# Laying the first step of the FFN part's layers into the last tile of the second attention

## The chip, the cores and the metric

The kernel runs on the 8 cores of one Trainium2 chip. Each core has five engines with queues of their own, each of which works strictly in its own order: TensorE (PE), VectorE (DVE), ScalarE (ACT), GpSimd (POOL) and SyncE (SP, which here only starts transfers). They meet through semaphores. The metric is the device time of the slowest core in microseconds (us). Before the change it is 1035.65 us, the median of 3 runs (1034.83 to 1036.93).

There are two programs, chosen at run time by a number that each core reads. A batch entry (4 of them, 1024 tokens each) takes a pair of cores: the even core ("part 0") delivers tokens 0 to 639, the odd core ("part 1") the other three tiles of 128 tokens. No core waits for another.

## The reference, cut to what matters

```python
x  = L0_attn_x                                   # (4, 1024, 128)
xn = layernorm(x)
x  = x + attn0(xn) + ffn0(xn)                    # softmax attention; quantized linear layer
xn = layernorm(x)
x  = x + attn1(xn) + layers(xn)

def attn1(x):                                    # gated linear recurrence, 16 heads of 64
    q, k, v = silu(x @ Wq), silu(x @ Wk), silu(x @ Wv)
    q, k = l2norm(q), l2norm(k)
    g, beta = sigmoid(x @ Wf - dt_bias), sigmoid(x @ Wb)
    # per step: o_t = (q_t . state) * g_t ; state = A * state + beta_t * k_t v_t^T
    o = o * rsqrt(mean(o * o) + eps) * norm_w * sigmoid(x @ Wg + bg)
    return o @ Wo                                # "output products"

def layers(x):                                   # L1_ffn: 6 layers
    for i in range(6):
        q, k, v = split(shift_tokens(x) @ Wqkv[i])
        q, k = rotary(l2norm(q) * qs), rotary(l2norm(k) * ks)
        x = local_attention(q, k, v) @ Wo[i] + x # windows of 32 tokens
        h = layernorm(shift_tokens(x)) @ W1[i] + b1
        x = (a * gelu(gate)) @ W2[i] + b2 + x    # a, gate = split(h)
    return x
```

`attn1` and `layers` both read the same `xn`; neither needs the other's result. They are only added at the end.

## The kernel before, in words

The work of a core goes through three phases in the order of the text: the first attention with its linear layer, the second attention (`attn1`, functions `l1_act`, `l1_pe`, `l1_dve`, `l1_pool`), and the layers (`ffn_sp`, `ffn_pool`, `ffn_act`, `ffn_pe`, `ffn_dve`). Every order is written out by hand; there is no scheduler.

The second attention goes over tiles of 128 tokens, part 0 over five with outputs, part 1 over five that only add to the state and three with outputs. For the last of them (m = outs-1), DVE makes the masked weights `Wd` (L1333), PE the outputs in the bank pair `PA` (L1104, L1107, between them the output products of the tile before, L1138), DVE multiplies by the gate, `o1` (L1342), takes the mean square of ACT's `sqo` (L1352) and its inverse root by a chain of small operations, and scales `og` (L1356). PE then turns `og` (`turn_o`, L1086), ACT copies it to `oT`, PE multiplies by `wo` (L1138, 16 matmul instructions), and DVE adds the result to `X` (`add_y`, L1296), which counts up `y_kept`.

The layers are cut into steps, one for a layer and a tile. A step's parts are spread over loop rounds n: in round n an engine does some work of step n+2 (projections, rotary multiplication, sums of squares, first guess of the roots), some of n+1 (refined roots, scaling, turning, scores), some of n and before. The two parts have different orders, `first_part(n)` for part 0 and `second_part(n)` for part 1. Rounds start at n = -4; round -2 is the first that does something: step 0 up to its roots. Its work on DVE is: `tables` (four products of rotary tables with scales, L1978), `rotate_q` and `rotate_k` (L1988, L1989, from the projections in `PR`), sums (L2005), floor, shift and guess of the roots (L2022, L130, L134). On PE it is the projections of q and k (L1744) and in part 1 the first half of v; on ACT the squares (L1578). POOL then adds the rotated halves (L1497) and refines the roots (`refine`, L1512 to L1521); this stands in its round -1 in part 1, and half of it in -2 in part 0. `rotate_k` of the second half (part 1) stands in round -1 on DVE, ahead of the scaling of q; in part 0 the scaling of k (L2042) stands first in round -1. Before any of it, `kT` is cleared, half by POOL (L1483) and half by DVE (L1970).

All five engines of the layers' phase start, before, with a wait for `y_kept` of the last tile, because the layers' tiles lie in SBUF and in PSUM banks where the second attention's tiles lay:

```python
dve.wait_ge(l1["y_kept"], len(plan.outs))
dve.memset(kT[0:D1, 1], 0.0).then_inc(s["zeroed_too"], 1)
```

Of the kernel before, what the change touches and what calls it, by code (L numbers as in the profile page):

```python
# [65 lines left out]
class Plan:  # L66
# [4 lines left out]
    def __init__(self, first, states, outs):  # L71
        self.queries, self.first, self.states, self.outs = outs[-1] + 1, first, states, outs
        self.steps = []
        for l in range(DEPTH):
# [807 lines left out]
def l1_attn_phase(nc, io, keep):  # L882
# [3 lines left out]
    with ExitStack() as ctx:  # L886
# [5 lines left out]
        nw = keep["nw"]  # L892
        qs, ks, vs = sb("qs1", [P, INNER]), sb("ks1", [P, INNER]), sb("vs1", [P, INNER])
        fs, twoG = sb("fs1", [P, INNER]), sb("gs1", [P, 2, INNER])
        sqa, sqb, sqo = (sb(n, [P, INNER]) for n in ("sqa1", "sqb1", "sqo1"))
        bt, bv = sb("bt1", [P, NT, HEADS]), sb("bv1", [P, NT, HEADS])
# [3 lines left out]
        qT, kT, qdT = sb("qT1", [P, NCH, P]), sb("kT1", [P, NCH, P]), sb("qdT1", [P, NCH, P])  # L900
        vp, kp = sb("vp1", [P, INNER]), sb("kp1", [P, INNER])
        Wd = sb("Wd1", [P, 2, NCH, P])

        St, StA = sb("St", [P, NCH, P]), sb("StA", [P, NCH, D1])
        diagonal = [(slice(a * D1, a * D1 + D1), St[a * D1:a * D1 + D1, :, a * D1:a * D1 + D1]) for a in range(2)]
        zeros = sb("zeros1", [1, 512], BF16)
# [3 lines left out]

        PA, PB = ps("PA1", [P, 2, 512]), ps("PB1", [P, 2, 512])
# [55 lines left out]
        def l1_act(act, plan):  # L967
            l0_act = keep["l0_act"]
            def follow(plan):
# [79 lines left out]
                for m in range(outs):  # L1049
# [10 lines left out]
                keep_turned(outs - 1, oT, PA, "o_turned", "oT_kept")  # L1060

            follow(plan)

        def l1_pe(pe, plan):
# [4 lines left out]
            def follow(plan):  # L1069
# [135 lines left out]
                for m in range(outs):  # L1205
# [40 lines left out]
        def l1_dve(dve, plan):  # L1246
# [3 lines left out]
            def follow(plan):  # L1250
# [72 lines left out]
                for m in range(outs):  # L1323
# [12 lines left out]
                    if ahead:  # L1336
# [3 lines left out]
                        norms(n + 1)  # L1340
                    dve.wait_ge(s["o_ready"], m + 1)
# [14 lines left out]
                    dve.tensor_tensor(heads(og[:]), heads(og[:]), wide(ro[:]), ALU.mult).then_inc(s["o2_ready"], 1)  # L1356
                add_y(outs - 1)
# [6 lines left out]
def l1_ffn_phase(nc, io, keep):  # L1364
# [7 lines left out]
    with ExitStack() as ctx:  # L1372
# [3 lines left out]

        tab = {k: sb("t_" + k, [P, OWN, D1]) for k in rot}
        qc, kc = sb("qc", [P, INNER]), sb("kc", [P, INNER])
        t2q, t2k = sb("t2q", [P, INNER]), sb("t2k", [P, INNER])
        sqa, sqb = sb("sqa", [P, INNER]), sb("sqb", [P, INNER])  # L1380

# [3 lines left out]
        qT = sb("qT", [P, NCH, P])  # L1385

        kT = sb("kT", [P, 2, NCH, WINDOW + OWN * P])
        V = sb("V", [P, 2, 2, NCH, D1])

        V2 = sb("V2", [P, 2, WINS, 2, NCH, D1])  # L1390
        mx, den, rden = (sb(n, [P, HEADS]) for n in ("mx", "den", "rden"))
        E = sb("E", [P, INNER])
        TP = sb("TP", [P, NCH, P])
        on, oT = sb("on", [P, INNER]), sb("oT", [P, NCH, P])
# [4 lines left out]
        PS, PR = ps("PS", [P, 2, 512]), ps("PR", [P, 2, 512])  # L1399
        PO, PT1, PM, PF = ps("PO", [P, 512]), ps("PT1", [P, 512]), ps("PM", [P, 512]), ps("PF", [P, 512])  # L1400
# [43 lines left out]
        def ffn_sp(sp, plan):  # L1444
            def follow(plan):
# [118 lines left out]
        def ffn_act(act, plan):  # L1564
            act.wait_ge(consts, FFN_IN)

            def follow(plan):
                steps, N, real, whole, i = view(plan)
                at = counting(plan)
                act.wait_ge(l1["y_kept"], len(plan.outs))  # L1570
# [141 lines left out]
                for n in range(-4, N + 6):  # L1712
                    (second_part if plan.first else first_part)(n)

            follow(plan)
# [718 lines left out]
```

## Time and profile before

| | before |
|---|---|
| median of 3 runs | 1035.65 us (1034.83 to 1036.93) |
| profiled execution, its time | 1037.05 us |
| span of its slowest core (core 7) | 1035.2 us |
| spans of the 8 cores | 1028.2 to 1035.2 us |
| busy share PE / DVE / ACT / POOL | 81% / 81% / 59% / 35% |

The span runs from a core's first instruction to its last; the execution's time is 1.85 us longer. Busy shares are means over three phases with different limits. A timeline row gives the start, the length, engine, line of the kernel and the operation as output<-inputs, and in square brackets how long the engine had been idle before it and what ended that. Several instructions of one kind in a row are merged to one row ("x4"). A projection of 512 columns counts as two instructions ("x2"), as does an output product; a turn counts as one.

### The profile page before, as it was taken

The numbers are of one execution on the slowest core, as the hardware profiler recorded it, in microseconds if no ns is written. First come the engines' busy times: TensorE is split into PE (matmuls) and PEld (weight loads), VectorE is DVE, ScalarE is ACT, GpSimd is POOL, SyncE is SP. The second block draws the span as 40 slices with busy tenths as digits, with TensorE's granted clock in tenths as the row PEclk, the third lists the DMA queues.
The fourth block names the chain that finished last, engine by engine and source line by source line (L and its number), as shares of the span: only waits on it lengthen the run. The fifth ranks groups of instructions, "written<-read, shape, count | busy, mean of one in ns | idle before, by whom it ended". The sixth has DMA issues, their size and how long they took to land.

```text
span 1035.2 us, 24868 instructions; the slowest of 8 cores (1028.2 to 1035.2 us)
## 1 busy us (share of the span) xinstructions
PE 840.2 (81%) x9828; PEld 564.2 (55%) x9828; DVE 842.9 (81%) x1791; ACT 611.0 (59%) x1118; POOL 359.6 (35%) x610
## 2 busy tenths in 40 slices
PE   1578877777888888468989998778899899989984
PEld 0224655555664566335656666555666566656663
DVE  3898898988727687568999998788999999989962
ACT  1575767777874653034666666556566666657651
POOL 6248830000003321263434443343444344434420
PEclk9999999999999999678999999999999999999995
DMA  5500000000000000111221153024213511522110
GB/s 160 168 0 1 2 3 3 3 2 2 3 2 1 2 1 31 71 41 42 64 61 42 42 149 77 2 87 118 62 42 106 120 42 42 149 64 55 42 43 8
DMA packets 35242, 50.63 MB, mean 49 GB/s; under 512 B 6960, under 2 KB 19502, under 8 KB 34350
## 3 DMA queue, kind: packets, MB, share of 16 engines
q1 hardware_dynamic: 28358, 38.46, 14.5%
q10 hardware_dynamic: 6760, 10.48, 3.2%
q8 instruction: 81, 1.33, 0.6%
q14 instruction: 43, 0.35, 0.1%
HBM read 21.45 MB, written 0.20 MB: 21 GB/s over the span
## 4 chain that ended last, share of the span: by engine, by line
DVE 44%; PE 26%; issue 11%; ACT 9%; POOL 7%; SPq 1%; DMA 1%; DVEq 0%; POOLq 0%; ACTq 0%
DVE mxh L802 7%; PE pO L626 4%; PE pS L601 3%; DVE ss L2005 3%; DVE qc L1988 3%; ACT sqb L1578 3%; DVE kc L2042 3%; ACT sqa L1578 3%; PE PF L1859 3%; DVE qc L2037 2%; DVE H L2087 2%; DVE t2k L1989 2%; PE PR L1744 2%; DVE XA L2097 2%; DVE kc L1988 2%
## 5 line engine op out<-in xcount | busy, mean ns | idle before, releaser
L1744 PE MATMUL PR<-Wqkv,XA 128*128 128x512 f32 x320 | 177.6, 639 | 39.1 <-ACT sqa L1578 21.0
L802 DVE TENSOR_REDUCE mxh<-pS 128x1 f32<-128x512 f32 x256 | 159.2, 683 | 18.0 <-PE pS L601 17.0
L508 ACT ACTIVATE PT<-pE 128x512 f32<-128x512 f32 x256 | 135.5, 607 | 35.6 <-PE pE L614 34.4
L1497 POOL TENSOR_TENSOR qc<-qc,t2q 128x512 f32<-128x512 f32 x52 | 65.1, 1273 | 172.2 <-DVE t2q L1989 172.1
L1497 POOL TENSOR_TENSOR kc<-kc,t2k 128x512 f32<-128x512 f32 x54 | 91.6, 1717 | 71.1 <-DVE t2k L1989 71.1
L614 PE MATMUL pE<-qTe,kT 64*128 64x128 bf16 x1024 | 83.7, 224 | 7.6 <-ACT PT L508 7.1
L1744 PEld LDWEIGHTS PR<-Wqkv,XA 128*128 128x128 f32 x320 | 50.6, 199 | 58.3 <-issue 54.3
L1598 ACT ACTIVATE qT<-PS 128x512 f32<-128x512 f32 x52 | 31.1, 598 | 74.0 <-PE PS L1760 74.0
L626 PE MATMUL pO<-PT,Vaug 128*9 128x128 f32 x2048 | 69.3, 278 | 0.0
L1608 ACT ACTIVATE kT<-PS 64x512 f32<-64x512 f32 x108 | 63.9, 592 | 7.4 <-PE PS L1760 4.6
L614 PEld LDWEIGHTS pE<-qTe,kT 64*128 64x128 bf16 x1024 | 57.2, 97 | 15.0 <-ACT PT L508 12.3
L405 POOL COPY XA<-XN 64x128 f32<-64x128 f32 x10 | 2.9, 287 | 172.3 <-ACT XN L497 172.0
L601 PE MATMUL pS<-kT,qTm 64*128 64x512 bf16 x128 | 48.4, 440 | 17.1 <-DVE mxh L802 16.0
L601 PE MATMUL pS<-kT,Ktok 64*128 64x512 bf16 x128 | 45.0, 420 | 18.2 <-DVE mxh L802 18.1
L1815 PE MATMUL PO<-V,TP 128*32 128x128 f32 x1664 | 57.1, 278 | 2.2 <-issue 1.5
L1618 ACT ACTIVATE E<-E 128x512 f32<-128x512 f32 x52 | 32.9, 632 | 41.4 <-DVE E L2058 41.4
L1786 PE MATMUL PS<-kT,qT 128*32 128x128 f32 x1664 | 56.2, 276 | 0.0
L1786 PEld LDWEIGHTS PS<-kT,qT 128*32 128x32 f32 x1664 | 42.2, 109 | 24.7 <-issue 24.7
L626 PEld LDWEIGHTS pO<-PT,Vaug 128*9 128x9 f32 x2048 | 50.6, 92 | 8.0 <-issue 1.7
L1826 PE MATMUL PM<-oT,Wo 128*128 128x128 f32 x416 | 53.3, 281 | 1.5 <-DVE xm L2018 0.8
L1826 PEld LDWEIGHTS PM<-oT,Wo 128*128 128x128 f32 x416 | 48.4, 191 | 6.7 <-issue 4.8
L1841 PEld LDWEIGHTS PF<-xnT,W 128*128 128x128 f32 (+1 forms) x312 | 39.8, 185 | 22.1 <-ACT G L1634 15.2
(300 smaller groups left out, 2038.6 us busy)
## 6 DMA issues: line engine op xcount, KB each, us to landing
V<-V SPq DMA_DIRECT2D x156, 128.0 KB, 2.4
V<-V SPq DMA_DIRECT2D x104, 64.0 KB, 2.1
Wqkv<-in_L_ffn_Wqkv ACTq DMA_DIRECT2D x4, 1536.0 KB, 7.1
Wqkv<-in_L_ffn_Wqkv SPq DMA_DIRECT2D x2, 1536.0 KB, 7.4
Wo<-in_L_ffn_Wo ACTq DMA_DIRECT2D x4, 512.0 KB, 10.3
W<-in_L_ffn_W ACTq DMA_DIRECT2D x4, 341.0 KB
Wo<-in_L_ffn_Wo SPq DMA_DIRECT2D x2, 512.0 KB, 8.7
W<-in_L_ffn_W SPq DMA_DIRECT2D x2, 341.0 KB
```

What stands on the lines that cost most here:

```text
L508: act.activation(PT[:, (n * HEADS + h) % RING, 4 * part:4 * part + 4], pE[:, e % BANKS], ACT.Exp, scale=SCALE0).then_inc(s["exp_done"], 1)
L601: pe.matmul(pS[:, j % BANKS, :], twoQ[n % 2][r, h // 2, :], kT[r, h // 2, a * 512:a * 512 + 512], start=True, stop=True).then_inc(s["s_rea ...
L614: mm = pe.matmul(pE[:, e % BANKS, j % 4, :], kT[r, h // 2, j * P:j * P + P], qTe[r, h // 2, :], start=True, stop=True)
L626: mm = pe.matmul(pO[r:r + D0 + 1, q, :], Vaug[:, j, h, :], PT[:, (n * HEADS + h) % RING, j, :], start=(j == 0), stop=(j == NT - 1), skip_g ...
L802: dve.tensor_reduce(mxh[:, h, a:a + 1], pS[:, j % BANKS, :], AX_X, ALU.max).then_inc(s["max_done"], 1)
L1497: ins = pool.tensor_tensor(dst, dst, halves(t2[:])[:, :, e, :], ALU.add)
L1578: act.activation(bank(dst, h), PR[:, h, :], ACT.Square).then_inc(s[done], 1)
L1608: ins = act.activation(kT[r, a, 4 * h:4 * h + 4, WINDOW + P * u:WINDOW + P * u + P], chunks(PS[r, h, :]), ACT.Copy)
L1744: pe.matmul(PR[:, h, :], tile(XA, n), Wqkv[:, l % 2, c:c + 512], start=True, stop=True)\
L1786: mm = pe.matmul(PS[r:r + WINDOW, g, (c % 4) * P:(c % 4) * P + P], qT[:, c, r:r + WINDOW], kT[:, :, c, k:k + D1], start=False, stop=(c % 4 ...
L1815: mm = pe.matmul(PO[r:r + WINDOW, (c % 4) * P:(c % 4) * P + P], TP[:, c, r:r + WINDOW], V2[:, i[n] % 2, w, :, c, :], start=True, stop=True ...
L1826: mm = pe.matmul(yA, Wo[:, steps[n][0] % 2, c, :], oT[:, c, :], start=(c == 0), stop=(c == NCH - 1))
```

## The change

Step 0 of the layers up to its roots (round -2) is issued by PE, ACT and DVE inside the second attention's last tile. Each engine's layer program is now handed back as a function `layers(first, last)`; the second attention calls `layers(-4, -1)` (rounds -4 to -2) in its last tile, and the rest, `layers(-1)`, follows it. A second call, `layers(-1, plan.joint)`, does nothing, since `joint` is -1 in both plans, so the output products of the last tile come next in both parts.

- DVE: `layers(-4, -1)` stands behind the last `Wd` and ahead of `o1`. The clearing of half of `kT` goes behind the tables in the same place.
- PE: it stands behind the last tile's outputs and ahead of `turn_o(outs - 1)`. The rest waits for `y_kept`.
- ACT: it stands ahead of the wait for `o1`.
- POOL: the waits for `y_kept` at the start become waits for earlier events (`w_ready`, `g_ready`, `gw_ready`); only the clearing of `V2` (`clear_v2`) waits for `y_kept` now. SP waits for `y_kept` before it copies V.
- In `second_part` DVE's second wait for roots (`roots_done(n + 3)`) stays only where `whole(n - 1)` holds.
- Tiles are placed anew so that what step 0 writes lies in memory that is free by then: `on`, the tables, `qc`, `kc`, `t2q` and the small ones where `XN` and `W5` lay, `t2k`, `sqa`, `sqb`, `qT`, `V`, `E`, `TP` behind the end of the second attention's tiles. `PR` takes the banks of `PB`, `PS` those of `PC`, `PO` and `PT1` those of `PA`, `PM` and `PF` those of `PD`.

```diff
@@ l1_act @@
+                    if m + 1 == outs:
+                        layers(-4, -1)
                     act.wait_ge(s["o1_ready"], m + 1)
...
                 keep_turned(outs - 1, oT, PA, "o_turned", "oT_kept")
+                layers(-1, plan.joint)
@@ l1_pe @@
+
+                pe.wait_ge(s["g_kept"], 2 * outs)
+                layers(-4, -1)
                 turn_o(outs - 1)
+                layers(-1, plan.joint)
                 pe.wait_ge(s["oT_kept"], outs)
@@ l1_dve @@
                         sums(n + 1)
                         norms(n + 1)
+                    else:
+                        layers(-4, -1)
                     dve.wait_ge(s["o_ready"], m + 1)
@@ ffn_sp @@
                     if n == 0:
                         sp.wait_ge(s["zeroed"], 1)
+                        sp.wait_ge(l1["y_kept"], len(plan.outs))
@@ ffn_pool @@
-                pool.wait_ge(l1["y_kept"], len(plan.outs))
+
+                pool.wait_ge(l1["w_ready"], 2 * len(plan.outs))
+                pool.wait_ge(l1["g_ready"], 2 * len(plan.outs))
+                pool.wait_ge(l1["gw_ready"], len(plan.outs))
...
                     pool.wait_ge(s["k_summed"], 1)
+                    pool.wait_ge(l1["y_kept"], len(plan.outs))
@@ ffn_act @@
-                act.wait_ge(l1["y_kept"], len(plan.outs))
@@ ffn_pe @@
-                pe.wait_ge(l1["y_kept"], len(plan.outs))
-                pe.wait_ge(l1["o1_ready"], len(plan.outs))
-                pe.wait_ge(l0["xa_set"], 2 * OWN)
...
+                def layers(first, last=N + 6):
+                    if first == -4:
+                        pe.wait_ge(l0["xa_set"], 2 * OWN)
+                    if last > first == plan.joint:
+                        pe.wait_ge(l1["y_kept"], len(plan.outs))
+                    for n in range(first, last):
+                        (second_part if plan.first else first_part)(n)
@@ ffn_dve @@
-                dve.wait_ge(l1["y_kept"], len(plan.outs))
-                dve.memset(kT[0:D1, 1], 0.0).then_inc(s["zeroed_too"], 1)
...
                     ch.after()
+                    if n == 0:
+                        dve.memset(kT[0:D1, 1], 0.0).then_inc(s["zeroed_too"], 1)
...
-                    if real(n + 2) or whole(n - 1):
+                    if whole(n - 1):
                         roots_done(n + 2 + 1)
...
+                def layers(first, last=N + 6):
+                    if first == -4:
+                        dve.wait_ge(l1["g_ready"], 2 * len(plan.outs))
```

DVE's order in part 1, from the last `Wd` of the second attention, before:

```order
2019 L1333 TENSOR_TENSOR Wd<-PD,Wqkv 128x512
2020 L1342 TENSOR_TENSOR o<-PA,fs 128x1024
2021 L1296 TENSOR_TENSOR X<-PD,X 128x128
2022 L1350 TENSOR_TENSOR og<-o,gs 128x1024
2023 L1352 TENSOR_REDUCE so<-sqo 128x16
```

and after the change, first behind the last `Wd`, then (six rows on) at the end of the inserted piece:

```order
2019 L1346 TENSOR_TENSOR Wd<-PD,Wqkv 128x512
2020 L2009 TENSOR_TENSOR t_cos_q<-cos_q,qk_scales 128x320
2021 L2009 TENSOR_TENSOR t_sin_q<-sin_q,qk_scales 128x320
2022 L2009 TENSOR_TENSOR t_cos_k<-cos_k,qk_scales 128x320
2023 L2009 TENSOR_TENSOR t_sin_k<-sin_k,qk_scales 128x320
2024 L2012 MEMSET kT 64x5376
2025 L2021 TENSOR_TENSOR qc<-PR,t_cos_q 128x512
```

```order
2031 L2038 TENSOR_REDUCE ss<-sqa 128x16
2032 L2038 TENSOR_REDUCE ss<-sqb 128x16
2033 L2055 TENSOR_SCALAR ss<-ss 128x32
2034 L132 TENSOR_SCALAR rr<-ss 128x32
2035 L136 TENSOR_SCALAR rr<-rr 128x32
2036 L1357 TENSOR_TENSOR o<-PA,fs 128x1024
```

The gated output `o` stands behind 16 instructions of step 0 that stood behind the last `X` before. At the end of the second attention, before:

```order
2036 L1296 TENSOR_TENSOR X<-PD,X 128x128
2037 L1970 MEMSET kT 64x5376
2038 L1978 TENSOR_TENSOR t_cos_q<-cos_q,qk_scales 128x320
2039 L1978 TENSOR_TENSOR t_sin_q<-sin_q,qk_scales 128x320
2040 L1978 TENSOR_TENSOR t_cos_k<-cos_k,qk_scales 128x320
2041 L1978 TENSOR_TENSOR t_sin_k<-sin_k,qk_scales 128x320
2042 L1988 TENSOR_TENSOR qc<-PR,t_cos_q 128x512
```

and after the change:

```order
2051 L1371 TENSOR_TENSOR og<-og,ro 128x1024
2052 L1309 TENSOR_TENSOR X<-PD,X 128x128
2053 L2021 TENSOR_TENSOR kc<-PR,t_cos_k 128x512
2054 L2022 TENSOR_TENSOR t2k<-PR,t_sin_k 128x512
2055 L2070 TENSOR_TENSOR qc<-qc,rr 128x1024
```

Behind `X` comes at once the work of round -1: the second half of k, then the scaling of q.

PE's order in part 1 at the same place, before (`PA` turns the output, `PD` takes the output products, `PR` the projections of the layers):

```order
2176 L1107 MATMUL PA<-vp,Wd 128x64 x2
2177 L1138 MATMUL PD<-wo,oT 128x128
2178 L1086 MATMUL PA<-ident,og 128x128 x8
2179 L1138 MATMUL PD<-wo,oT 128x128 x8
2180 L1744 MATMUL PR<-Wqkv,XA 128x512 x6
2181 L1760 MATMUL PS<-ident,qc 128x128 x4
```

and after the change:

```order
2177 L1116 MATMUL PA<-vp,Wd 128x64 x2
2178 L1147 MATMUL PD<-wo,oT 128x128
2179 L1768 MATMUL PR<-Wqkv,XA 128x512 x5
2180 L1095 MATMUL PA<-ident,og 128x128 x8
2181 L1147 MATMUL PD<-wo,oT 128x128 x8
2182 L1768 MATMUL PR<-Wqkv,XA 128x512
```

Five of the six projections ahead of the first turn of `qc` (both halves of q and k, the first of v) now stand ahead of `turn_o`; the sixth stays behind the output products. In part 0 it is four ahead and the two halves of v behind.

## Rows read from the trace of the kernel before

**Rows 1.** Per core: span, mean granted clock of TensorE.

```profile
core 6: 1032.3 us, clock 0.959
core 7: 1035.2 us, clock 0.958
```

**Rows 2.** Page, part 4: the chain that ended last, by engine.

```profile
DVE 44%; PE 26%; issue 11%; ACT 9%; POOL 7%; SPq 1%; DMA 1%; DVEq 0%; POOLq 0%; ACTq 0%
```

**Rows 3.** Timeline of core 7, VectorE: start, length (us), line, output<-inputs, idle before.

```profile
409.88 0.68 DVE L1333 TENSOR_TENSOR Wd<-PD,Wqkv 128x512 f32<-128x512 f32 x1
416.55 1.22 DVE L1342 TENSOR_TENSOR o<-PA,fs 128x1024 f32<-128x1024 f32 x1 [5.98 <-PE PA L1107]
430.74 0.29 DVE L1296 TENSOR_TENSOR X<-PD,X 128x128 f32<-128x128 f32 x1 [6.96 <-PE PD L1138]
432.28 4.54 DVE L1970 MEMSET kT<- 64x5376 f32 x1 [1.25 <-issue]
436.74 0.42 DVE L1978 TENSOR_TENSOR t_cos_q<-cos_q,qk_scales 128x320 f32<-128x320 f32 x1
438.39 0.69 DVE L1988 TENSOR_TENSOR qc<-PR,t_cos_q 128x512 f32<-128x512 f32 x1
446.83 0.18 DVE L134 TENSOR_SCALAR rr<-rr 128x32 int32<-128x32 int32 x1
450.38 0.69 DVE L1988 TENSOR_TENSOR kc<-PR,t_cos_k 128x512 f32<-128x512 f32 x1 [3.37 <-POOLq L1522]
```

**Rows 4.** Timeline of core 7, TensorE, same columns.

```profile
423.84 1.97 PE L1086 MATMUL PA<-ident,og 128*128 128x128 f32 x8 [7.12 <-DVE og L1356]
426.92 3.79 PE L1138 MATMUL PD<-wo,oT 128*128 128x128 f32 x16 [1.11 <-ACT oT L981]
431.13 2.71 PE L1744 MATMUL PR<-Wqkv,XA 128*128 128x512 f32 x4 [0.43 <-issue]
```

**Rows 5.** Timeline of core 7, GpSimd.

```profile
431.09 0.95 POOL L1481 MEMSET V<- 32x1024 f32 x1 [29.26 <-DVE X L1296]
432.09 4.58 POOL L1483 MEMSET kT<- 64x5376 f32 x1
455.29 7.37 POOL L1531 MEMSET V<- 64x2048 f32 x4
462.75 2.49 POOL L1497 TENSOR_TENSOR qc<-qc,t2q 128x512 f32<-128x512 f32 x2
```

**Rows 6.** Timeline of core 7, VectorE, at two other places.

```profile
307.23 0.91 DVE L1257 MEMSET St<- 128x1024 f32 x1 [0.16 <-issue]
464.00 1.27 DVE L2022 TENSOR_SCALAR ss<-ss 128x32 f32<-128x32 f32 x1
```

**Rows 7.** Timeline of core 6, VectorE.

```profile
355.54 1.22 DVE L1342 TENSOR_TENSOR o<-PA,fs 128x1024 f32<-128x1024 f32 x1 [6.16 <-PE PA L1107]
369.73 0.29 DVE L1296 TENSOR_TENSOR X<-PD,X 128x128 f32<-128x128 f32 x1 [6.96 <-PE PD L1138]
377.39 0.69 DVE L1988 TENSOR_TENSOR qc<-PR,t_cos_q 128x512 f32<-128x512 f32 x1
391.36 1.23 DVE L2042 TENSOR_TENSOR kc<-kc,rr 128x1024 f32<-128x1024 f32 x1 [3.37 <-POOLq L1522]
```

**Rows 8.** Timeline of core 6, TensorE.

```profile
370.12 2.33 PE L1744 MATMUL PR<-Wqkv,XA 128*128 128x512 f32 x4 [0.43 <-issue]
384.38 3.74 PE L1744 MATMUL PR<-Wqkv,XA 128*128 128x512 f32 x4 [1.22 <-ACT sqb L1578]
392.64 1.97 PE L1760 MATMUL PS<-ident,kc 128*128 128x128 f32 x8 [4.53 <-DVE kc L2042]
```

**Rows 9.** Core 7 in stretches of 4 us: busy us by engine, granted clock, DMA.

```profile
420.00:424.00 4.00, 0.16 (x1) 0.17 (x2) 3.37 (x13) 0.00 (x0) 0.00 (x0) 0.50 0.00 0
432.00:436.00 4.00, 1.84 (x4) 0.53 (x2) 3.72 (x1) 0.00 (x0) 3.94 (x2) 0.92 0.00 0
468.00:472.00 4.00, 4.00 (x36) 2.38 (x37) 3.16 (x6) 1.12 (x2) 1.24 (x4) 0.50 0.02 4
```

More of the change, by code:

```diff
@@ L73, in __init__ @@
         self.steps = []
+        self.joint = -1
         for l in range(DEPTH):
@@ L965, in l1_pool, with l1_act @@
             follow(plan)
-        def l1_act(act, plan):
+        def l1_act(act, plan, layers):
             l0_act = keep["l0_act"]
@@ L1060, in follow, with l1_pe @@
                 keep_turned(outs - 1, oT, PA, "o_turned", "oT_kept")
+                layers(-1, plan.joint)
             follow(plan)
-        def l1_pe(pe, plan):
+        def l1_pe(pe, plan, layers):
             l0_pe = keep["l0_pe"]
@@ L1244, in l1_pe, with l1_dve @@
             follow(plan)
-        def l1_dve(dve, plan):
+        def l1_dve(dve, plan, layers):
             l0_dve = keep["l0_dve"]
@@ L1356, in follow @@
                     dve.tensor_tensor(heads(og[:]), heads(og[:]), wide(ro[:]), ALU.mult).then_inc(s["o2_ready"], 1)
+                layers(-1, plan.joint)
                 add_y(outs - 1)
@@ L1397, in l1_ffn_phase @@
         G, H = sb("G", [P, 3, P]), sb("H", [P, 3, P])
-        PS, PR = ps("PS", [P, 2, 512]), ps("PR", [P, 2, 512])
-        PO, PT1, PM, PF = ps("PO", [P, 512]), ps("PT1", [P, 512]), ps("PM", [P, 512]), ps("PF", [P, 512])
+        sb("gap", [P, keep["l1_end"] - nc.sbuf_base], mybir.dt.uint8)
+        t2k = sb("t2k", [P, INNER])
+        sqa, sqb = sb("sqa", [P, INNER]), sb("sqb", [P, INNER])
+        qT = sb("qT", [P, NCH, P])
+        V = sb("V", [P, 2, 2, NCH, D1])
+        E = sb("E", [P, INNER])
+        TP = sb("TP", [P, NCH, P])
+        PO, PT1 = ps("PO", [P, 512]), ps("PT1", [P, 512])
+        PR, PS = ps("PR", [P, 2, 512]), ps("PS", [P, 2, 512])
+        PM, PF = ps("PM", [P, 512]), ps("PF", [P, 512])
         heads = lambda t: t.rearrange("p (h d) -> p h d", d=D1)
@@ L1710, in second_part @@
                         weights(n - 1)
-                for n in range(-4, N + 6):
-                    (second_part if plan.first else first_part)(n)
-            follow(plan)
+                def layers(first, last=N + 6):
+                    for n in range(first, last):
+                        (second_part if plan.first else first_part)(n)
+                return layers
+            return follow(plan)
         def ffn_pe(pe, plan):
@@ L1956, in second_part @@
                         project_v(n + 2, 0)
-                for n in range(-4, N + 6):
-                    (second_part if plan.first else first_part)(n)
-            follow(plan)
+                def layers(first, last=N + 6):
[3 more added lines that the diff above has]
+                        pe.wait_ge(l1["y_kept"], len(plan.outs))
+                    for n in range(first, last):
+                        (second_part if plan.first else first_part)(n)
+                return layers
+            return follow(plan)
         def ffn_dve(dve, plan):
@@ L2194, in second_part, with layers @@
                         invert(n + 1)
-                for n in range(-4, N + 6):
-                    (second_part if plan.first else first_part)(n)
-            follow(plan)
+                def layers(first, last=N + 6):
+                    if first == -4:
+                        dve.wait_ge(l1["g_ready"], 2 * len(plan.outs))
+                    for n in range(first, last):
+                        (second_part if plan.first else first_part)(n)
+                return layers
+            return follow(plan)
         return {"sp": ffn_sp, "pool": ffn_pool, "act": ffn_act, "pe": ffn_pe, "dve": ffn_dve}
@@ L2207, in store_phase @@
         sem = lambda n: ctx.enter_context(nc.semaphore(n))
+        ctx.enter_context(nc.psum_tensor("other", [P, 2, 512], F32))
         turned = ctx.enter_context(nc.psum_tensor("turned", [P, 2, 2, 512], F32))
@@ L2324, in program @@
                 l0["act"](act, plan)
-                l1["act"](act, plan)
-                ffn["act"](act, plan)
+                layers = ffn["act"](act, plan)
+                l1["act"](act, plan, layers)
+                layers(plan.joint)
             by_plan(act, keep, program)
@@ L2333, in program @@
                 l0["pe"](pe, plan)
-                l1["pe"](pe, plan)
-                ffn["pe"](pe, plan)
+                layers = ffn["pe"](pe, plan)
+                l1["pe"](pe, plan, layers)
+                layers(plan.joint)
                 store["pe"](pe, plan)
@@ L2343, in program @@
                 l0["dve"](dve, plan)
-                l1["dve"](dve, plan)
-                ffn["dve"](dve, plan)
+                layers = ffn["dve"](dve, plan)
+                l1["dve"](dve, plan, layers)
+                layers(plan.joint)
                 store["dve"](dve, plan)
```

35 lines of the change are left out of this document (17 added, 18 removed).

## The prediction

> **What bounds the kernel now.** I read the spans of the cores first, since the slowest core is the time. Core 7 is the slowest with 1035.2 us, core 6 is the slowest even one with 1032.3 [rows 1]. The odd cores run the program with three output tiles, the even ones that with five, so both must be followed. A gain in one program alone would be worth at most 2.9 us, the distance between them. Next comes the chain that ended last: DVE has 44% of it, PE 26% and 11% is issue [rows 2]. No engine is full; the end is set by a chain that passes from one engine to the next. So the time falls by what a link of that chain gives up, and the place to look is the seam between the second attention and the layers. There I read the timelines engine by engine.
>
> On core 7 DVE finishes the last Wd at 410.56 (409.88 + 0.68), then waits 5.98 us for PE's outputs until 416.55. The last X starts at 430.74, after 6.96 us of waiting. Then kT is cleared (432.28, 4.54 us), the tables follow (436.74), the first rotation of step 0 starts at 438.39, its last guess of roots at 446.83. It waits 3.37 us for POOL's refinement and starts the second half of k at 450.38 [rows 3]. PE has its own holes: 7.12 us before it turns the output at 423.84, 1.11 us before the products at 426.92 [rows 4]. The reader should see two serial chains, each full of waits, one behind the other: the attention's tail (416.55 to 431.03) and step 0 up to its refined roots (432.28 to 450.38).
>
> **The seam before, cut into terms (part 1, core 7).** From the start of o at 416.55 to the second half of k at 450.38 it is 33.83 us [rows 3]:
> - tail, o to the end of X: 430.74 + 0.29 - 416.55 = 14.48
> - gap before the clearing: 1.25 (the row's bracket)
> - clearing and tables: 438.39 - 432.28 = 6.11
> - step 0, first rotation to the end of the guess: 446.83 + 0.18 - 438.39 = 8.62
> - wait for the refinement: 3.37
>
> **After, part by part.** Clearing and tables are issued behind the last Wd, at 410.56. They are the same instructions, 6.11 us, and end at 416.7; the cover is the 5.98 us in which DVE waited, so at most 0.1 us sticks out. Were that cover gone, all 6.11 would be paid again. POOL's own clearing (0.95 and 4.58 us [rows 5]) moves to the same time and ends near 416.3; it is needed only when kT is filled, long after.
>
> The first rotation now waits for a projection, which PE issues behind the outputs, at about 416.5. The before trace has four such instructions (two projections) in 2.71 us with the clock at 0.92 in that stretch [rows 4, 9] and in 3.74 us on core 6 at half clock [rows 8]; one projection is then 0.9 to 1.9 us. PE comes from dense work here, so I take 1.0: rotation starts at 417.5. The squares and rotations that alternate between ACT and DVE are the same, so step 0 takes its 8.62 us and ends at 426.1. All of the attention's tail is behind it in DVE's queue: o starts at 426.1 instead of 416.55, 9.6 us later, and turn_o, oT, the products and X all wait for it. The tail itself is a chain of its own instructions, 14.48 us, during which PE is as idle as before and as slow (1.97 us for 8 turns, 3.79 for 16 products [rows 4], clock 0.50 [rows 9]). X ends at 440.6.
>
> What is late next? POOL adds q and refines the roots between 421 and 430, within the tail, so the 3.37 us of waiting go. The second half of k (projected by about 423) is rotated right behind X. The 1.25 us gap stood in front of a memset and a wait; behind X now stands an operation whose input is there. I take 0 and keep 1.25 as its bound. The same point is thus reached at 440.6 against 450.38 before:
> 0.95 + 8.62 + 14.48 = 24.05 instead of 33.83, a gain of 9.8 us.
> The terms that vanish from the path are 1.25 + 6.11 + 3.37 = 10.73; the new one is the wait for the projection, 0.95.
>
> Part 0 (core 6). The same sum: o at 355.54, X ends at 370.02, the first rotation at 377.39, k scaled from 391.36 [rows 7], turned from 392.64 [rows 8]. Here the two halves of v come behind X: before they lay hidden at 384.38 (3.74 us), now PE must do them between y_kept and the turn of k, in 2.33 (the row at 370.12, likewise behind the products) to 3.74 us, while the scaling of k takes only 1.23. Step 0's part of the chain is 377.39 to 391.36 less the 3.37 of waiting, 10.6 us. So the turn starts 0.95 + 10.6 + 14.48 + 0.4 + 2.33 = 28.8 us after 355.54, at 384.3 instead of 392.64: 8.3 us earlier, with the slower v 6.9. Some of the 10.6 was PE's half clock, which the earlier place has less of; I estimate 9 in all. As core 6 has 2.9 us in hand, the odd cores still set the end.
>
> Everything else. The moved tiles and banks change no shape and no count. The transfers for V wait for y_kept, which now comes 9.6 us later (440.6), but V's first copies need step 0's v, which ACT takes at about the same time. POOL's clearing of V2 (7.37 us at 455.29 [rows 5]) still stands behind the sums of step 0 and would start near 445.5; it moves with the rest. The dropped wait for roots in part 1 guards nothing that round -1 doesn't wait for itself. What follows step 0 has no outside anchor, so it should keep the gain to the end.
>
> **The sum.** Against its own profiled time of 1037.05 (span 1035.2 and 1.85 around it): 1037.05 - 9.8 = 1027.25. The median of the runs shown is 1.4 lower, 1035.65 - 9.8 = 1025.85. I take 1025.9. Bounds of the unknown: the projection at half clock costs 0.9 more, the gap 1.25 more, small stalls of DVE beside POOL's refinement up to 1 us: 7 us of gain, 1028.8. On the other side PE enters round -1 warm: up to 2 us more (below), 1023.8.
>
> **A rule weighed.** DVE's memset took 4.54 us while POOL's of the same size ran beside it for 4.58 [rows 3, 5]. Elsewhere, with nothing on POOL, DVE cleared 1024 elements in 0.91 us [rows 6], 0.89 ns each against 0.84 ns here, so neither slowed the other. The Trainium skill ("SBUF — State Buffer", "SBUF: two separate sides") says that DVE in a two-port mode and POOL take a shared port by an exclusive lock, and whichever comes second stands still until the first instruction ends. By that rule DVE's clearing would wait for POOL's, which starts first in the new order too. On the two memsets the trace disagrees; on small operations it agrees: a 0.18 us operation took 1.27 us beside POOL's addition [rows 6, 5].
>
> **Rivals.**
> A. DVE's clearing is held up by POOL's. In the new order the tables are between, so DVE meets POOL's large memset in mid-run: it would start at 416.3 and end at 420.8, the rotation is 3.3 us late, and the gain is 6.5: 1029.2. For it speaks the stretched operation, against it the pair of memsets. 0.11.
> B. More than the sum: PE stays at full clock where it was at half before. From 468 to 472 PE was busy 4.00 us at clock 0.50 [rows 9], turning, projecting and weighting values on the chain; at full clock 2 us of it go: 1023.9. For it: the new order leaves PE less idle between X and these steps. Against: what made it slow there is a hole inside step 1's softmax, which stays. 0.15.
> C. The gain isn't kept in one program. If something that I don't see holds part 0 (v behind X, then V2's clearing), its cores still end at 1032.3: the time falls by 2.9 to 1032.7. Against it: 8.3 us are counted there from rows. 0.07. That nothing at all changes, because the tail's 9.6 us of delay return elsewhere, I give 0.03, at 1035.6.
> D. Slower. PE's clock: if the holes around X leave PE at 1.2 GHz for long, each us of its work on the chain costs another. PE is 26% of the chain [rows 2]; the gain of 9.8 is eaten when 9.8 / 0.26 = 38 us more than before run at half clock, and 45 us would make it 1035.65 + 1.9 = 1037.6. Before, PE was back at 0.92 within 432 to 436 right behind the products [rows 9], which speaks against it. 0.03.
>
> **How the numbers follow.** The forecast has 0.61, A 0.11, B 0.15, C 0.07, no change 0.03, D 0.03. A measurement of this kernel can tell about 0.2% (2.1 us) from no change. Forecast, A, B and C are all faster by more: 0.94; within: 0.03; slower: 0.03. The range goes from beyond B (1022.5) to beyond A (1030.3) and leaves C and what lies behind it out.
>
> **What would show it.** Right: on the odd cores clearing and tables stand in DVE's wait ahead of o; o about 9.6 us later than 416.55; X ends near 440.6; no wait on the refinement behind X; the second half of k near 440.7; on the even cores the turn of k near 384 with two projections right before it. A would show as a memset on DVE of 8 us or one that starts at POOL's end; B as clock 1.00 from 455 to 465 on; C as one program whose spans don't move; D as clock 0.50 over tens of us behind X. Step 0 taking far more than 8.6 us under the attention would break the sum first.

## The result, and the profile after

The median of the changed kernel is 1025.76 us (4 runs, 1024.11 to 1029.38); the kernel before, on the same chip, has 1036.29 (4 runs, 1034.83 to 1040.27). The ratio is 0.989, with a 95% interval of 0.9865 to 0.9915: 10.5 us less, where 9.8 were forecast. The forecast time was 1025.9. The profiled execution took 1024.11 us, the span of its slowest core 1022.3.

The page's chain of waits and the spans of the same two cores as in [rows 1, 2]:

```profile
DVE 46%; PE 26%; issue 10%; ACT 9%; POOL 7%; DMA 1%; SPq 1%; DVEq 0%; POOLq 0%; ACTq 0%
core 6: 1018.5 us, clock 0.966
core 7: 1022.3 us, clock 0.966
```

The split between engines is nearly the same, so the chain of the whole span doesn't tell where the time went. The timeline of the seam does. Core 7, VectorE (start, length, line, output<-inputs, idle before):

```profile
406.69 0.68 DVE L1346 TENSOR_TENSOR Wd<-PD,Wqkv 128x512 f32<-128x512 f32 x1
407.29 0.48 DVE L2009 TENSOR_TENSOR t_cos_q<-cos_q,qk_scales 128x320 f32<-128x320 f32 x1
...
410.15 4.54 DVE L2012 MEMSET kT<- 64x5376 f32 x1 [1.18 <-issue]
414.62 0.62 DVE L2021 TENSOR_TENSOR qc<-PR,t_cos_q 128x512 f32<-128x512 f32 x1
...
422.37 0.18 DVE L136 TENSOR_SCALAR rr<-rr 128x32 int32<-128x32 int32 x1
422.46 1.22 DVE L1357 TENSOR_TENSOR o<-PA,fs 128x1024 f32<-128x1024 f32 x1
...
436.71 0.29 DVE L1309 TENSOR_TENSOR X<-PD,X 128x128 f32<-128x128 f32 x1 [6.96 <-PE PD L1147]
436.92 0.68 DVE L2021 TENSOR_TENSOR kc<-PR,t_cos_k 128x512 f32<-128x512 f32 x1
437.51 0.68 DVE L2022 TENSOR_TENSOR t2k<-PR,t_sin_k 128x512 f32<-128x512 f32 x1
438.11 1.22 DVE L2070 TENSOR_TENSOR qc<-qc,rr 128x1024 f32<-128x1024 f32 x1
```

Tables and clearing now stand where DVE waited 5.98 us [rows 3]. Step 0 follows, and `o` starts when it ends. Behind the last X the second half of k starts without a gap and without a wait. TensorE and GpSimd of the same core:

```profile
412.54 0.56 PE L1116 MATMUL PA<-vp,Wd 128*128 128x64 f32 x4
...
413.21 1.88 PE L1768 MATMUL PR<-Wqkv,XA 128*128 128x512 f32 x4
416.56 1.10 PE L1768 MATMUL PR<-Wqkv,XA 128*128 128x512 f32 x2 [1.47 <-ACT sqa L1602]
...
429.81 1.97 PE L1095 MATMUL PA<-ident,og 128*128 128x128 f32 x8 [8.51 <-DVE og L1371]
432.89 3.79 PE L1147 MATMUL PD<-wo,oT 128*128 128x128 f32 x16 [1.11 <-ACT oT L987]
```

```profile
408.44 4.58 POOL L1507 MEMSET kT<- 64x5376 f32 x1
...
426.55 0.25 POOL L1545 TENSOR_TENSOR rr<-tp,rr 128x32 f32<-128x32 f32 x1
```

The last outputs end at 413.10 (412.54 + 0.56). POOL has the refined roots at 426.80 (426.55 + 0.25), eleven us before the scaling of q at 438.11 uses them. TensorE turns and multiplies in the 1.97 and 3.79 us of [rows 4].

**A measure that doesn't scatter.** Spans mix the seam with what lies ahead of it. So for every core I take the seam from the end of the last outputs on PE to the same operation in both kernels: the scaling of q on the odd cores (L2037 before, L2070 after), the first turn of k on the even ones. On core 7 after it is 438.11 - 413.10 = 25.01 us. Before, these rows of core 7 (TensorE, then VectorE) give 451.59 - 416.44 = 35.15:

```profile
415.88 0.56 PE L1107 MATMUL PA<-vp,Wd 128*128 128x64 f32 x4
...
440.50 3.91 PE L1744 MATMUL PR<-Wqkv,XA 128*128 128x512 f32 x4 [6.66 <-ACT sqa L1578]
```

```profile
451.59 1.22 DVE L2037 TENSOR_TENSOR qc<-qc,rr 128x1024 f32<-128x1024 f32 x1
```

Over the cores:

| | odd seam, us | even seam, us | odd: scaling of q to the end |
|---|---|---|---|
| before | 34.8 to 35.15 | 37.2 | 582.0 to 584.4 |
| after | 24.9 to 25.0 | 26.5 to 27.1 | 583.5 to 584.4 |

The gain is 10.1 us on core 7 and on core 6 (37.20 - 27.07). Behind the seam the odd cores give back little of it: from the scaling of q to the end they need 583.9 us on average after, 583.3 before. The even cores gain a little more there: from the first turn of k to the end 639.7 to 641.4 us before, 637.6 to 638.8 after. Which step that comes from stays open. Core 7's span fell by 12.9: 3.3 lie ahead of the seam (outputs end at 413.10, not 416.44), 10.1 in it, and 0.6 come back behind it. I don't count the 3.3 as the change's, because where the outputs end differs from core to core and from run to run of one kernel. In one execution of a kernel with before's order (experiment 8) it is 411.72 on core 1 and 418.78 on core 3.

### The profile page after: what moved, and what is told of

The parts are those of the page before. It is cut to its first block, busy times and chain, and to the rows that moved or that the text cites. A ratio compares the mean times of both kernels' runs of the same rounds, so it can differ in the third digit from the quotient of the medians.

```text
span 1022.3 us, 24867 instructions; the slowest of 8 cores (1016.4 to 1022.3 us)
## 1 busy us (share of the span) xinstructions
PE 834.7 (82%) x9828; PEld 561.5 (55%) x9828; DVE 842.1 (82%) x1791; ACT 609.8 (60%) x1118; POOL 362.0 (35%) x610
## 4 chain that ended last, share of the span: by engine, by line
DVE 46%; PE 26%; issue 10%; ACT 9%; POOL 7%; DMA 1%; SPq 1%; DVEq 0%; POOLq 0%; ACTq 0%
DVE mxh L804 8%; PE pO L628 4%; PE pS L603 3%; DVE ss L2038 3%; DVE qc L2021 3%; ACT sqb L1602 3%; DVE kc L2075 3%; ACT sqa L1602 3%; PE PF L1885 3%; DVE t2k L2022 2%; DVE H L2120 2%; DVE qc L2070 2%; DVE XA L2130 2%; DVE kc L2021 2%; PE PR L1768 2%
## 5 line engine op out<-in xcount | busy, mean ns | idle before, releaser
L1768 PE MATMUL PR<-Wqkv,XA 128*128 128x512 f32 x320 | 173.8, 626 | 32.2 <-ACT sqa L1602 16.7
L1867 PE MATMUL PF<-xnT,W 128*128 128x128 f32 (+1 forms) x312 | 49.0, 296 | 4.1 <-ACT G L1658 2.4
```

The lines of the kernel that those rows point to most:

```text
L1768: pe.matmul(PR[:, h, :], tile(XA, n), Wqkv[:, l % 2, c:c + 512], start=True, stop=True)\
L1867: mm = pe.matmul(fwide[0:w, k, :], W1[:, steps[m][0] % 2, first + c:first + c + w], xnT[:], start=True, stop=True)
```

## The experiments

Ratios are to the kernel before on the same chip; experiments 1 to 4, 5 to 8, and 9 and 10 shared a chip each. The changed kernel itself ran beside 5 to 8 (as 5) and beside 9 (as 10), not beside 1 to 4. Its three ratios differ by up to 0.003, so differences of that size are read from the seams. Diffs are against the changed kernel unless said otherwise.

**1. After's memory and banks, before's order.** Does the placement alone do anything?

```diff
-                    if m + 1 == outs:
-                        layers(-4, -1)
...
-                layers(plan.joint)
+                dve.wait_ge(keep["l1"]["y_kept"], len(plan.outs))
+                layers(-4)
```

> The changed kernel's tiles and PSUM banks, with the order of the kernel before: step 0's round -2 is issued behind the last y_kept on PE, ACT and DVE, POOL's clearings too, and DVE has its second wait for roots back. Theory (the gain is made at the seam by the new order): same as the kernel before, ratio 1.000 +- 0.002; on odd cores 33.8 us from the start of o to the second half of k. Rival (part of the gain is made upstream, by the new places of the tiles: the last Wd of core 7 ended 3.2 us earlier, that of core 6 2.4 us earlier): 2 to 3 us faster than before, ratio 0.997 to 0.998, with the whole second attention moved forward on all cores.

Measured: 1.0023 (1.0006 to 1.0041); odd seams 34.6 to 35.1 us, even 36.9 to 37.15. The seams are before's, and so is the stretch behind them (583.4 to 583.8 on the odd cores). The new placement gives nothing by itself; the whole gain is the order's. The time is even 0.2% longer, with an interval just above 1; no seam shows it, and its cause stays open.

**2. The dropped wait for roots put back** (part 1, DVE).

```diff
-                    if whole(n - 1):
+                    if real(n + 2) or whole(n - 1):
                         roots_done(n + 2 + 1)
+                    if whole(n - 1):
```

> The changed kernel with one wait put back: in part 1 DVE waits at the end of round -2 for POOL's refined roots, as in the kernel before; the piece now stands ahead of o. Theory: this wait, which the prediction costed at nothing, is worth the full refinement here, since o stands behind it: o starts 3.4 us later or more (refinement of 3.4 to 4.2 us behind the guess), so odd cores end about 4 us later, even cores don't change, time about 1029.5 against 1025.8. Rival (it guards nothing that costs): same time as the changed kernel, 1025.8.

Measured: 0.9931 (0.9908 to 0.9954); odd seams 28.1 to 28.4, even 26.9 as in after. Core 7, VectorE:

```profile
420.16 0.18 DVE L136 TENSOR_SCALAR rr<-rr 128x32 int32<-128x32 int32 x1
423.72 1.22 DVE L1357 TENSOR_TENSOR o<-PA,fs 128x1024 f32<-128x1024 f32 x1 [3.37 <-POOLq L1546]
```

The wait that my prediction counted at nothing would stand at the end of round -2, with the whole tail queued behind it: DVE idles 3.37 us ahead of `o`. It costs 3.1 to 3.4 us of the odd cores' seam, a third of the gain.

**3. The refinement issued too late.** POOL refines the first half of the roots only behind `y_kept`, so that nothing hides it.

```diff
+                    if k == 1:
+                        pool.wait_ge(l1["y_kept"], len(plan.outs))
```

> The changed kernel, but POOL's first refinement of the roots waits for the last y_kept, so that it stands behind X again as before the change, while clearing, tables and step 0's rotations stay under the attention. Theory by the timeline: in part 1 POOL then refines for 3.4 us behind X, of which the rotation of k's second half hides 1.2, and its additions of k follow: about 2.2 us later; in part 0 the two projections of v hide part: about 2 us later; time about 1028. By the prediction's sum, which counts the wait for the refinement with its full 3.37 us: 1029.1. Rival (what DVE waits for behind X is something else): no change.

Measured: 0.9927 (0.99 to 0.9954); odd seams 27.0 to 27.2 (2.1 longer), even 29.3 to 29.4 (2.7 longer on average). Core 7:

```profile
441.63 1.23 DVE L2072 TENSOR_TENSOR qc<-qc,rr 128x1024 f32<-128x1024 f32 x1 [2.24 <-POOLq L1548]
```

On the odd cores hiding the refinement is worth 2.1 us, not 3.37: 1.2 of its length lies beside the second half of k, which doesn't need it once the early wait is gone.

**4. Step 0 in the other wait.** Tables and clearing stay, but DVE's step 0 moves behind `og`, into the 6.96 us in which it waits for the output products. ACT's squares and PE's projections are laid among the turns and products.

```diff
@@ l1_pe @@
-                layers(-4, -1)
+                layers.project_q()
                 turn_o(outs - 1)
-                layers(-1, plan.joint)
+                layers.project_k()
@@ l1_dve @@
-                        layers(-4, -1)
+                        layers.tables()
...
-                layers(-1, plan.joint)
+                layers(-4, -1)
```

> The changed kernel with step 0 laid one hole further: only tables and the clearing of kT stand ahead of o; rotations, sums and the guess of the roots stand behind og's scaling, in DVE's 6.96 us of waiting for the output products. PE projects q ahead of turn_o, k between turn_o and the output products, v (part 1) behind them; ACT squares q ahead of the copy of oT and k behind it. Theory (at the seam two serial chains stand one behind the other and only holes hide work): o starts at once, about 9.3 us earlier than in the changed kernel; X moves from 24 to about 17 us behind the outputs (two projections of k, up to 3.7 us at half clock, are between turn and products); then 1.5 to 2 us of waiting for the refinement remain. 5 to 6 us faster than the changed kernel, about 1020. Rival (PE's clock and the alternation of PE, ACT and DVE eat it: the projections of k at 1.2 GHz delay the products and the roots come last): within 2 us of the changed kernel, 1024 to 1028.

Measured: 0.9859 (0.9839 to 0.9879); odd seams 20.1 to 20.4, even 22.5 to 22.6. The odd seams are 4.7 us shorter than after's, a little less than the 5 to 6 expected. By the ratios it is 3.2 us, but these are of different executions of before, and their intervals overlap. Core 7, VectorE:

```profile
409.98 4.54 DVE L2027 MEMSET kT<- 64x5376 f32 x1 [1.18 <-issue]
414.45 1.15 DVE L1357 TENSOR_TENSOR o<-PA,fs 128x1024 f32<-128x1024 f32 x1
...
421.52 0.68 DVE L2036 TENSOR_TENSOR qc<-PR,t_cos_q 128x512 f32<-128x512 f32 x1
...
429.91 0.28 DVE L1309 TENSOR_TENSOR X<-PD,X 128x128 f32<-128x128 f32 x1
...
433.37 1.22 DVE L2085 TENSOR_TENSOR qc<-qc,rr 128x1024 f32<-128x1024 f32 x1 [1.99 <-POOLq L1546]
```

The idle 6.96 us ahead of X is filled. Two waits are left: `o` starts 1.47 us behind the outputs (412.98), held by the clearing, and 1.99 us of refinement stick out again. About 1 us more goes behind the seam, where the odd cores need 585 us. In the windows (busy time of PE, PEld, DVE, ACT, POOL, then the granted clock, DMA share and GB/s), this kernel and then after:

```profile
432.00:436.00 4.00, 1.98 (x7) 1.25 (x6) 1.22 (x1) 0.80 (x2) 3.48 (x6) 0.60 0.17 42
436.00:440.00 4.00, 4.00 (x11) 1.91 (x10) 2.42 (x3) 1.56 (x4) 3.74 (x3) 0.55 0.70 177
```

```profile
436.00:440.00 4.00, 2.33 (x11) 1.29 (x10) 2.62 (x4) 0.52 (x1) 1.66 (x1) 0.92 0.00 0
440.00:444.00 4.00, 2.85 (x13) 1.26 (x11) 2.29 (x3) 1.27 (x3) 3.73 (x4) 1.00 0.41 101
```

Right behind the seam PE has the lower of its two clocks for most of 8 us here and the full one in after. That the 1 us is this clock's is likely, not shown.

**5. The changed kernel once more,** on the second chip.

> The changed kernel once more, on the chip of the three runs beside it. Theory: as the seam's 10 us say, ratio to the kernel before 0.989 to 0.991; from the end of the last outputs to the scaling of q 24.9 to 25.0 us on odd cores (before 35.0).

Measured: 0.9877 (0.9845 to 0.991), a little below the 0.989 to 0.991 expected; odd seams 24.5 to 24.9.

**6. Experiment 4, with POOL clearing DVE's half of `kT` too.** Against experiment 4:

```diff
@@ ffn_pool @@
+                pool.memset(kT[0:D1, 1], 0.0).then_inc(s["zeroed_too"], 1)
@@ ffn_dve @@
-                    if n == 0:
-                        dve.memset(kT[0:D1, 1], 0.0).then_inc(s["zeroed_too"], 1)
```

> The kernel of the experiment with step 0 in the wait for the products, with DVE's clearing of half of kT given to POOL. There o started 1.1 to 1.4 us behind the last outputs, since tables (2.0), a gap of 1.18 and the clearing (4.54) outlast DVE's wait for them. Theory: o starts 0.1 us behind the outputs again, all of the seam 1.1 to 1.3 us shorter: 19.0 us from outputs to the scaling of q on odd cores instead of 20.3, ratio about 0.985. Rival (POOL's clearing, now 11 us long, holds up its additions of q, or the shared port DVE's work): no gain or a loss up to 1 us.

Measured: 0.986 (0.9829 to 0.9891); odd seams 20.1 to 20.3, unchanged. `o` starts 0.1 us behind the outputs, as meant. But from `o` to the first rotation it is 8.1 to 8.4 us instead of 7.07, and one row of core 7 (VectorE) holds most of it:

```profile
420.45 1.14 DVE L1368 TENSOR_SCALAR so<-so 128x16 f32<-128x16 f32 x1
```

In experiment 4 the same operation took 0.17 us. POOL's second clearing ran from 416.99 to 421.56, and DVE's small operation ended at 421.59, with it. On core 1 it took 1.42 us, and ended with POOL's clearing as well (420.44, 420.41). What DVE gained by dropping the clearing it lost by standing beside it.

**7. q early.** POOL clears all. q is projected before PE turns the output of the second last tile, so DVE rotates and sums it in its wait for outputs; k is projected right behind the outputs and rotated behind `og`.

```diff
@@ l1_pe @@
+                    if not ahead:
+                        pe.wait_ge(s["g_kept"], 2 * outs)
+                        layers.project_q()
@@ ffn_dve @@
+                def begin():
+                    dve.wait_ge(l1["g_ready"], 2 * len(plan.outs))
+                    tables(0)
+                    rotate_q(0, 0)
+                    rotate_q(0, 1)
+                    norm_q(0)
```

> POOL clears all of kT; PE projects step 0's q before it turns the output of the tile before, so that in its 6 us wait for the last outputs DVE does the tables, both rotations of q and its sums; k is projected right behind the outputs, and its rotation, sums and the guess of the roots lie in the wait for the products. Theory (what counts is only how much of step 0 lies in waits of DVE): o at the outputs, the guess 3.5 to 5 us behind og instead of 8.5, the refinement under the products: 15.5 to 17 us from outputs to the scaling of q on odd cores (25.0 in the changed kernel), 8 us faster than the changed kernel, ratio 0.981 to 0.983. Rival (PE's idle stretches and half clock give back what the seam gains): ratio not below 0.985.

Measured: 0.9854 (0.9816 to 0.9893); odd seams 18.9 to 19.15, even 20.3. The seam is 1.2 us shorter than experiment 6's, and 2 us longer than the 15.5 to 17 expected. The ratio doesn't tell the two apart (0.986 there), and it misses the 0.981 to 0.983 expected. Core 7, POOL and then VectorE:

```profile
413.36 4.57 POOL L1515 MEMSET kT<- 64x5376 f32 x1
417.90 2.45 POOL L1524 TENSOR_TENSOR qc<-qc,t2q 128x512 f32<-128x512 f32 x2
```

```profile
414.68 1.22 DVE L1367 TENSOR_TENSOR og<-o,gs 128x1024 f32<-128x1024 f32 x1
...
417.06 0.90 DVE L1370 TENSOR_SCALAR so<-so 128x16 f32<-128x16 f32 x1
418.00 1.18 DVE L132 TENSOR_SCALAR ro<-so 128x16 int32<-128x16 int32 x1
419.22 1.17 DVE L136 TENSOR_SCALAR ro<-ro 128x16 int32<-128x16 int32 x1
```

Three operations of 0.17 us take 3.25: the first ends with POOL's clearing (417.93), the other two with each of its additions (about 419.1, and 420.35). That is 2.7 us on the chain.

**8. Before, without its second root wait** (the same wait as in 2, taken out of the kernel before).

```diff
-                    if real(n + 2) or whole(n - 1):
-                        roots_done(n + 2 + 1)
...
+                        roots_done(n + 2 + 1)
```

> The kernel before with one thing of the change: DVE's second wait for the refined roots is gone where nothing needs it (step 0, part 1), so that the second half of k is rotated while POOL refines. Theory: odd cores 1.2 us earlier at the scaling of q (33.8 instead of 35.0 us behind the outputs), even cores the same; ratio 0.999. Rival (POOL's refinement and DVE's rotation get in each other's way, or PE's clock): no change, 1.000.

Measured: 0.9987 (0.9966 to 1.0008), which tells nothing; odd seams 33.7 to 33.9, 1.2 us shorter than before's, which does. Even seams stay at 37.2. Core 7, VectorE:

```profile
444.89 0.18 DVE L134 TENSOR_SCALAR rr<-rr 128x32 int32<-128x32 int32 x1
444.98 0.69 DVE L1988 TENSOR_TENSOR kc<-PR,t_cos_k 128x512 f32<-128x512 f32 x1
...
448.44 1.23 DVE L2037 TENSOR_TENSOR qc<-qc,rr 128x1024 f32<-128x1024 f32 x1 [2.18 <-POOLq L1522]
```

The wait of 3.37 us [rows 3] splits into 1.2 that the dropped wait alone gives, by letting the rotation go first, and 2.2 of refinement proper, the same as the 2.24 of experiment 3.

**9. Experiment 7, with ACT clearing.** ScalarE writes zeros to the other half of `kT` behind its `sqo`. Against experiment 7:

```diff
+                    act.activation(kT[0:D1, 1].rearrange("p c t -> p (c t)"),
+                                   ident[0:D1, 0:1].broadcast_to([D1, NCH * (WINDOW + OWN * P)]), ACT.Copy, scale=0.0)\
+                       .then_inc(s["zeroed_too"], 1)
...
-                pool.memset(kT[0:D1, 1], 0.0).then_inc(s["zeroed_too"], 1)
```

> The kernel with step 0's q ahead of the last outputs, but the second half of kT is cleared by ACT (one copy scaled by 0 behind its square of o, where it was idle for 8.9 us) and not by POOL. With POOL's second clearing, three of DVE's small root operations took 0.90, 1.18 and 1.17 us instead of 0.17 beside POOL's additions of q, and from o to the end of og it was 9.9 us instead of 7.1. Theory (POOL's work beside DVE's small operations cost 2.8 us, since POOL's clearing pushed its additions to where these stand): with 4.6 us of POOL's work gone the additions lie beside o and og's product, small operations take 0.17 to 0.2 us, and the seam on odd cores falls from 19.1 to 16 to 16.5 us; 2.5 us faster than that kernel, ratio 0.981 to 0.984. Rival (DVE's small operations wait for something else, or ACT's clearing delays the copy of oT): 19 us again.

Measured: 0.9824 (0.9789 to 0.9858); odd seams 17.2 to 17.5, even 17.35. Core 7, ScalarE, POOL, VectorE:

```profile
411.55 4.67 ACT L1747 ACTIVATE kT<-ident 64x5376 f32<-64x5376 f32 x1
```

```profile
409.38 2.49 POOL L1525 TENSOR_TENSOR qc<-qc,t2q 128x512 f32<-128x512 f32 x2
```

```profile
410.67 2.29 DVE L1369 TENSOR_TENSOR og<-o,gs 128x1024 f32<-128x1024 f32 x1
...
414.12 0.17 DVE L1372 TENSOR_SCALAR so<-so 128x16 f32<-128x16 f32 x1
...
424.75 0.29 DVE L1313 TENSOR_TENSOR X<-PD,X 128x128 f32<-128x128 f32 x1 [2.82 <-PE PD L1149]
```

ACT had 7 us to spare there. The small operations are back at 0.17 us. POOL's addition, now earlier, meets `og` instead and holds it to 2.29 us, so the seam is 1 us longer than the 16 to 16.5 expected. This is the version with the shortest seams.

**10. The changed kernel a third time,** beside 9.

> The changed kernel beside it on the same chip: 24.9 us at the seam of odd cores, ratio 0.988 to 0.990.

Measured: 0.9909 (0.9882 to 0.9935), just above the 0.988 to 0.990 expected; odd seams 24.5 to 25.0. On that chip experiment 9 is 0.9909 - 0.9824 = 0.0085 below it, 8.8 us. The result and experiments 5 and 10 give the changed kernel 0.989, 0.9877 and 0.9909. That is 11.4, 12.8 and 9.4 us, on average 1.1 us more than the 10.1 of the seam, and each interval is some 5 us wide or more.

## Why the prediction came out, step by step

The sum went from the start of `o` (0.11 behind the outputs) to the second half of k. On after's core 7 that start would be 413.21.

| term, core 7 | forecast | measured after |
|---|---|---|
| wait for the first rotation | 0.95 | 414.62 - 413.21 = 1.41 |
| step 0, first rotation to guess, then `o` | 8.62 | 422.46 - 414.62 = 7.84 |
| tail, `o` to the end of X | 14.48 | 437.00 - 422.46 = 14.54 |
| gap behind X | 0 | -0.08 |
| sum | 24.05 | 23.71 |

**The tail** moved whole, to 0.06 us. **Clearing and tables** did go into the wait for the outputs, but the step "at most 0.1 sticks out" was mis-sized. I had cut the 1.25 us ahead of the clearing from it and let it vanish. The gap belongs to the memset and travels with it: 1.18 us "issue" ahead of it in the new place too. From the last Wd (407.37) to the clearing's end (414.69) it is 7.3 us, not 6.11, against 5.8 of cover (to 413.21). So the first rotation waits for the clearing, not for the projection (four instructions in 1.88 us, so the first pair done near 414.15).

**Step 0** is 0.7 us shorter than the term. PE now works there right behind the outputs, at a granted clock of 1.00 (412 to 420; before, from 440 to 444, it was 0.50). The pair of k's first projection took 1.10 us, where four such instructions took 3.91 at 440.50 before, and DVE no longer waits 0.37 for it. This is rival B in small, and at another place than I had it. It made up for the first miss; the two errors cancel to 0.3 us.

**The refinement.** The step whose reason failed is the sentence "the dropped wait for roots in part 1 guards nothing that round -1 doesn't wait for itself", costed at nothing. That it guards nothing is so. Its price isn't zero: it stands at the end of what is moved ahead of `o`, and kept there it would have brought the whole 3.37 us back (experiment 2). I gave all 3.37 to the refinement lying under the tail, which is worth only 2.1 to 2.2 of it once the wait is gone (experiments 3 and 8); the other 1.2 come from dropping the wait. The sum was right because the diff makes both edits; an engineer who took only the order from it would have got 6.7 us on the odd cores.

**Part 0.** The turn of k came 10.1 us earlier, not 8.3 (estimate 9). Core 6, VectorE and TensorE, to set beside [rows 7, 8]:

```profile
354.22 0.68 DVE L2021 TENSOR_TENSOR qc<-PR,t_cos_q 128x512 f32<-128x512 f32 x1
...
361.96 1.17 DVE L132 TENSOR_SCALAR rr<-ss 128x32 int32<-128x32 int32 x1
...
363.26 1.22 DVE L1357 TENSOR_TENSOR o<-PA,fs 128x1024 f32<-128x1024 f32 x1
```

```profile
377.86 2.41 PE L1768 MATMUL PR<-Wqkv,XA 128*128 128x512 f32 x4 [0.38 <-DVE X L1309]
380.11 1.04 PE L1784 MATMUL PS<-ident,kc 128*128 128x128 f32 x8
```

The two halves of v cost 2.41 us ahead of the turn, for which 2.33 were taken. Step 0 took 9.0 us to `o`, not 10.6. As foreseen the earlier place has less half clock, and it was worth more than I allowed: the granted clock was 1.00 from 352 to 360, where before it was 0.50 from 380 to 388, and the second four projections took 1.98 us instead of 3.74. The small operation of 1.17 us isn't part of that, since in before it took 1.19 (at 386.59).

**The rivals.** A, DVE's clearing held by POOL's: it took 4.54 us again, from 1.7 us after the start of POOL's 4.58, so no. My working of the rule was wrong here. The Trainium skill ("SBUF — State Buffer", "SBUF: two separate sides") gives the exclusive lock, in which the second stands still until the first has ended, for a DVE operation in a two-port mode and for one with two SBUF inputs, the latter only against a GpSimd operation that reads SBUF. A memset reads nothing, so it isn't of the second kind; that it is of the first was my assumption, and both kernels' rows speak against it. With `og`, which has two inputs in SBUF, the trace agrees on both counts. In experiment 9 it started beside POOL's addition, which reads SBUF, and ended 1.1 us after it (409.38 + 2.49 = 411.87; 410.67 + 2.29 = 412.96). In experiment 7 it took 1.22 us beside POOL's clearing, which reads nothing. The small operations of experiments 6 and 7 ended with the POOL instruction beside them, be it clearing or addition. By that rule they would have to be in a two-port mode, which no row shows.

B, PE at full clock where it was at half: on core 7 it was at 1.00 from 440 to 452 and at 0.72 and 0.86 in the next two windows, against 0.50 in [rows 9]. Yet the stretch behind the seam didn't get shorter (584.2 us, 583.6 before), so none of B's 2 us shows there, only the 0.7 in step 0:

```profile
452.00:456.00 4.00, 1.80 (x6) 1.25 (x6) 3.83 (x7) 1.80 (x3) 2.46 (x10) 0.72 0.00 0
456.00:460.00 4.00, 3.98 (x57) 2.04 (x59) 3.47 (x6) 1.29 (x3) 2.15 (x2) 0.86 0.02 4
```

C, the gain missing in one program: both programs have 9.8 us or more of it at the seam of every core. D, PE long at half clock behind X: it was at 0.92 from 436 to 440 and at 1.00 from 440 to 452. That nothing would change is refuted by every seam.

## What to carry to other kernels

Where the slowest core's chain runs through two serial pieces that don't need each other, lay one into the other's waits, and count what the last instruction of the moved piece waits for, since all the rest of that engine's queue is behind it. Compare the length of the changed stretch on every core and in several executions, not spans: 1.2 us were plain in the seam (33.9 against 35.1) and lost in the time. Then look at which waits are left: the moves of experiments 4, 7 and 9 took a further 7.6 us or so off the odd cores' seam (from 25.0 to 17.4), until DVE and POOL, at work side by side, held each other up.

## What the runs showed of the hardware

- DVE's memset of 64x5376 has 1.18 to 1.25 us of "issue" ahead of it wherever it stands (before, after, experiments 1 to 5, 8 and 10), with nothing to wait for. The memset of 128x1024 in [rows 6] has 0.16. Gap and row together are 1.06 ns an element for the one (5.72 us) and 1.04 for the other (1.07 us), so the gap looks like part of the clearing whose row starts late. That is an estimate from these rows, not shown.
- A DVE operation of 0.17 us on 128x16 elements took up to 1.42 us at the seam (experiment 6, core 1) beside POOL: it ends with POOL's instruction, be that a clearing or an addition. In before the same happens in earlier tiles (1.38 us at 369.65 on core 7, to the end of POOL's product at 371.00). A two-input product in SBUF took 2.29 us beside an addition, and 1.22 beside a clearing.
- POOL is held as well: in after a small product of the refinement, 0.24 us at 453.43, took 1.19 beside DVE's `og` (423.80 to 425.01):

```profile
423.92 1.19 POOL L1540 TENSOR_TENSOR tn<-rr 128x32 f32<-128x32 f32 x1
```

- ScalarE clears 64x5376 elements in 4.67 us; POOL took 4.58, and DVE 4.54 with the gap ahead of it. Beside it DVE's small operations kept their 0.17 us. POOL stood idle for nearly all of it on core 7, so whether it would be held isn't shown there.
- The point where the second attention's last outputs end scatters between cores and runs, with no difference in code: on the odd cores of the changed kernel's three profiles it is 409.07 to 416.67, on those of experiment 8 411.72 to 418.78. The granted clock of PE from 30 to 400 us goes with part of it (experiment 8: 0.98 on core 1, 0.95 on cores 3 and 5, which ended last, but 0.99 on core 7 with 414.50). The rest stays open.
